# z transposed by VectorE and a trip through DRAM instead of by TensorE

## The chip, the cores and the metric

The kernel runs on one core of one Trainium2 chip. The metric is the device time of one execution in microseconds. The engines are TensorE (PE, its weight loads PEld), VectorE (DVE), ScalarE (ACT), GpSimd (POOL) and SyncE (SP), which issues every DMA of this kernel.

## What is computed

One macaron block on 1024 tokens (4 batches of 256) of width 512: half a feed-forward, a gated linear attention with 32 heads of 128, and half a feed-forward again. The attention, cut to what matters here:

```
y   = y_intra + y_inter                     # per head: [tokens, 128]
rms = sqrt(mean(y*y, -1) + 1e-5)
y   = y / rms * gnorm_w
y   = y * (gate * sigmoid(gate))            # gate = x @ Wg.T
x   = x + y.reshape(B, L, H*D) @ Wo.T
# ffn: x + 0.5 * bitlinear(bitlinear(ln(x), w_gate) * bitlinear(ln(x), w_up), w_down)
```

## The kernel before

**Stages.** The first half computes the first feed-forward and the v projection. Then `attention` runs over 8 groups g of 4 heads. Last comes the second feed-forward (`second_ffn`).

**Order.** Every engine has a list of steps (`PROLOGUE` once, `ORDER` for each g; "+" belongs to the next g, "-" to the last g only). An engine runs its list strictly in order, each step behind semaphore waits. The steps on TensorE: `R` (10 for a group) rotary products of k and q; `G` (8, one for each tile n of 128 tokens) gate product; `S` (12) scores; `Y` (8) the y product; `T` (8) transpose of z; `O` (8) output product; `N` transposes of the second feed-forward's normalized x. R, G and O are 12 matmuls of 512 columns each (three passes of hi and lo halves over four chunks), S is 3.

**The way of z.** After `Y` n, ScalarE sums squares (its `Y`), GpSimd makes 1/rms (`rinv`, its `Y`), and VectorE multiplies y, 1/rms and the gate into `z` (its `Y`, line 1262), a tile with tokens on the partitions and a ring of four. TensorE's `T` (line 1353) transposes the four heads of z against the identity into one PSUM bank, `z_bank`. ScalarE's `T` (line 1215) scales by gnorm and rounds to `z_hi`, VectorE's `T` (line 1268) makes `z_lo`, the rest. `O` n takes both as its stationary operand, head by head. They have two slots. VectorE's `X` adds the product to x.

**Banks.** `G` and `O` share two PSUM banks (`mul_bank`) in the order in which TensorE runs them; a product waits until the one two places ahead has been read. y has one bank.

**The end.** In the last group VectorE also makes the statistics (`B`), the normalization (`N`) and the low halves (`D`) of the second feed-forward's first four tiles. After the last product TensorE makes four gate products ahead of the first up product; the first of them is made in two halves of 256 columns (`inner_tensor`). The ternary weights come from DRAM in three DMAs of 1408 KB at the end of SP's list.

Of the kernel before, what the change touches and what calls it, by code (L numbers as in the profile page):

```python
# [187 lines left out]
class FeedForward:  # L188
# [143 lines left out]

    def inner_tensor(self, pe, weights_ready):
        norm = self.norm
        head_gates = self.gate_bank + self.down_bank

        def product(m, s, i, n, bank, ready, cols=slice(0, HALF), k_ready=None):

            for k in range(KT):
                if k_ready:  # L340
                    k_ready(k)
                for part, xs in enumerate((self.x_hi, self.x_lo)):
                    last = pe.matmul(bank[:, cols], self.q[m][:, k, ds(i * P, P)],  # L343
                                     xs[:, k, s * HALF + cols.start:s * HALF + cols.stop],
                                     start=k + part == 0, stop=k == KT - 1 and part == 1)
            if ready:
                last.then_inc(ready.sem, 1)
# [15 lines left out]
        pe.wait_ge(norm.lo_done.sem, norm.lo_done.now(0, HEADSTART // 2))  # L363
        product(0, 0, 0, 0, head_gates[0], None, slice(0, HALF // 2), piece)
        pe.wait_ge(norm.lo_done.sem, norm.lo_done.now(0, HEADSTART))
        product(0, 0, 0, 0, head_gates[0], self.gate_ready, slice(HALF // 2, HALF))
        for i in range(1, GATE_LEAD):
# [1111 lines left out]
```

## Time and profile before

| | us |
|---|---|
| median of 3 runs | 1066.63 (1065.44 to 1067.11) |
| the profiled execution's own time | 1065.58 |
| its span in the profile | 1063.6 |

The span is the time from the first to the last instruction that the profiler recorded; 2.0 us of the execution's own time lie around it. A matmul's recorded duration includes the time that it takes to drain, which lies beside the next one; the pace of TensorE is read from the distance between two starts. The profile has no operation that transposes on VectorE, and no weight load whose elements lie apart in memory.

### The profile page before, as it was taken

The numbers are of one execution on the slowest core, as the hardware profiler recorded it, in microseconds if no ns is written. First come the engines' busy times: TensorE is split into PE (matmuls) and PEld (weight loads), VectorE is DVE, ScalarE is ACT, GpSimd is POOL, SyncE is SP. The second block draws the span as 40 slices with busy tenths as digits, with TensorE's granted clock in tenths as the row PEclk, the third lists the DMA queues.
The fourth block names the chain that finished last, engine by engine and source line by source line (L and its number), as shares of the span: only waits on it lengthen the run. The fifth ranks groups of instructions, "written<-read, shape, count | busy, mean of one in ns | idle before, by whom it ended". The sixth has DMA issues, their size and how long they took to land.

```text
span 1063.6 us, 16037 instructions
## 1 busy us (share of the span) xinstructions
PE 1051.0 (99%) x5306; PEld 801.6 (75%) x5306; DVE 639.7 (60%) x1323; ACT 559.8 (53%) x1476; POOL 442.7 (42%) x399
## 2 busy tenths in 40 slices
PE   7999999999999999999999999999999999999999
PEld 5444578878888888888888888888888888864444
DVE  6864631577568648756864775687477568754211
ACT  6644124657457546745654674566567456524310
POOL 1444100573544537354543635454363535224320
PEclk9999999999999999999999999999999999999999
DMA  9311043521303222030222204022220205000001
GB/s 369 166 61 65 0 158 94 178 79 31 119 0 80 77 72 79 26 125 1 80 64 86 79 21 129 1 80 54 96 78 23 80 1 185 18 1 1 0 20 60
DMA packets 36808, 78.19 MB, mean 74 GB/s; under 512 B 2144, under 2 KB 27488, under 8 KB 32640
## 3 DMA queue, kind: packets, MB, share of 16 engines
q1 hardware_dynamic: 36736, 77.28, 21.8%
q8 instruction: 40, 0.66, 0.3%
q14 instruction: 32, 0.26, 0.1%
HBM read 66.52 MB, written 10.75 MB: 73 GB/s over the span
## 4 chain that ended last, share of the span: by engine, by line
PE 96%; DVE 2%; DMA 1%; ACT 0%; issue 0%; SPq 0%; ACTq 0%; DVEq 0%
PE bank_u L1291 33%; PE bank_t L1291 20%; PE bank_g L1346 8%; PE bank_d L540 7%; PE bank_u L343 7%; PE bank_d L1291 6%; PE bank_g L343 5%; PE bank_g L843 4%; PE bank_g L1353 3%; PE bank_d L343 2%; DMA raw<-in_w_gate 1%; PE bank_t L154 1%; PE bank_u L862 0%; DVE q_lo L1239 0%; DVE wq_lo L1226 0%
## 5 line engine op out<-in xcount | busy, mean ns | idle before, releaser
L1134 POOL TENSOR_TENSOR rot_sin<-rot_sin,rotary_and_mask 128x512 f32<-128x512 f32 x80 | 104.3, 1306 | 153.6 <-ACT rot_sin L1168 153.6
L1247 DVE SCALAR_TENSOR_TENSOR prob<-bank_d,stats,prob 128x128 f32<-128x128 f32 x384 | 105.6, 341 | 51.2 <-PE bank_d L1291 43.4
L1262 DVE SCALAR_TENSOR_TENSOR z<-bank_g,rinv,z 128x128 f32<-128x128 f32 x256 | 72.0, 343 | 59.3 <-POOL rinv L1151 58.5
L1291 PE MATMUL bank_u<-wo_hi,z_t_hi 128*128 128x512 f32 x256 | 103.0, 402 | 0.0
L1291 PE MATMUL bank_u<-wg_hi,ax_hi 128*128 128x512 f32 x256 | 102.8, 401 | 0.0
L1291 PE MATMUL bank_t<-ax_hi,wq_hi 128*128 128x512 f32 x256 | 101.0, 395 | 0.1
L1291 PE MATMUL bank_u<-wg_hi,ax_lo 128*128 128x512 f32 x256 | 100.1, 391 | 0.0
L1291 PE MATMUL bank_u<-wo_hi,z_t_lo 128*128 128x512 f32 x256 | 100.0, 391 | 0.0
L1291 PE MATMUL bank_t<-ax_hi,wq_lo 128*128 128x512 f32 x256 | 99.7, 390 | 0.0
L1291 PE MATMUL bank_t<-ax_lo,wq_hi 128*128 128x512 f32 x256 | 99.7, 389 | 0.0
L1291 PE MATMUL bank_u<-wg_lo,ax_hi 128*128 128x512 f32 x256 | 99.7, 389 | 0.0
L1291 PE MATMUL bank_u<-wo_lo,z_t_hi 128*128 128x512 f32 x256 | 99.6, 389 | 0.0
L1346 PEld LDWEIGHTS bank_g<-v,prob 128*128 128x128 f32 x768 | 94.8, 191 | 4.5
L1149 POOL TENSOR_TENSOR sum_eps<-sumsq,eps 128x4 f32<-128x4 f32 x64 | 13.0, 203 | 201.3 <-ACT squares L1206 201.3
L1346 PE MATMUL bank_g<-v,prob 128*128 128x128 f32 x768 | 96.0, 275 | 0.0
L1206 ACT ACTIVATE squares<-bank_g 128x128 f16<-128x128 f32 x256 | 67.2, 276 | 51.1 <-PE bank_g L1346 50.7
L496 POOL TENSOR_TENSOR inner_lo_ffn<-prod_ffn,inner_hi_ffn 128x512 f16<-128x512 f32 (+1 forms) x44 | 53.6, 1219 | 92.9 <-ACT inner_hi_ffn L404 92.9
L1167 ACT ACTIVATE rot_sin<-bank_t 64x512 f32<-64x512 f32 x80 | 47.7, 596 | 79.7 <-PE bank_t L1291 79.1
L1194 ACT ACTIVATE prob<-g_rows,stats 128x128 f32<-128x128 f32 x256 | 81.1, 398 | 9.5 <-POOL g_rows L1146 9.1
L1231 DVE TENSOR_TENSOR rot_cos<-bank_t,rotary_and_mask 128x512 f32<-128x512 f32 x80 | 54.2, 686 | 49.0 <-ACT rot_sin L1168 48.2
L1239 DVE TENSOR_TENSOR q_lo<-rot_cos,q_hi 128x512 fp32r<-128x512 f32 x64 | 66.5, 1048 | 24.5 <-ACT q_hi L1176 23.7
L450 DVE TENSOR_TENSOR prod_ffn<-bank_u,gate_ffn 128x512 f32<-128x512 f32 x44 | 30.4, 690 | 78.2 <-PE bank_u L343 68.8
(162 smaller groups left out, 2529.4 us busy)
## 6 DMA issues: line engine op xcount, KB each, us to landing
g_rows<-g_rows_dram SPq DMA_DIRECT2D x32, 512.0 KB, 5.3
raw_qo<-in_w_q SPq DMA_DIRECT2D x8, 1024.0 KB, 8.1
raw_g<-in_w_g SPq DMA_DIRECT2D x8, 1024.0 KB, 4.9
raw_qo<-in_w_o SPq DMA_DIRECT2D x8, 1024.0 KB, 4.8
ternary<-q SPq DMA_DIRECT2D x3, 1408.0 KB, 4.9
q<-ternary SPq DMA_DIRECT2D x3, 1408.0 KB, 9.4
v_by_head<-v_tiles SPq DMA_DIRECT2D x16, 256.0 KB, 2.3
v<-v_by_head SPq DMA_DIRECT2D x8, 512.0 KB, 4.9
```

The lines of the kernel that those rows point to most:

```text
L343: last = pe.matmul(bank[:, cols], self.q[m][:, k, ds(i * P, P)], xs[:, k, s * HALF + cols.start:s * HALF + cols.stop], start=k + part == 0 ...
L496: pool.tensor_tensor(self.inner_lo[part].rearrange("p a n -> p (a n)"), self.prod[:, slot, :], self.inner_hi[part].rearrange("p a n -> p ( ...
L540: last = pe.matmul(self.down_bank[slot][:, cols], inner[:, f, ds(t * P, P)], self.q[2][:, f, cols], start=f + part == 0, stop=f == FT - 1 ...
L1134: pool.tensor_tensor(rot_b[:, n % 2, :], rot_b[:, n % 2, :], sin, ALU.mult).then_inc(sin_done.sem, 1)
L1194: last = act.activation(prob[:, b % 2, m, h, :], rows, ACT.Exp, bias=bias)
L1206: last = act.activation(junk[:, h, :], y_bank[:, h * D:(h + 1) * D], ACT.Square, scale=(4.0 / D) ** 0.5, accum_out=sumsq[:, n, h:h + 1])
L1231: dve.tensor_tensor(rot_a[:, n % 2, :], rot_bank[n % 2][:, :], cos, ALU.mult).then_inc(cos_done.sem, 1)
L1239: dve.tensor_tensor(rotated(1, n), rot_a[:, n % 2, :], rotated(0, n).bitcast(F32), ALU.subtract).then_inc(qk_lo_done.sem, 1)
L1247: last = dve.scalar_tensor_tensor(out=p, in0=s_bank[n % 2][:, h * P:(h + 1) * P], scalar=dt(g, 2 * b + kc, h), in1=p, op0=ALU.mult, op1=AL ...
L1262: last = dve.scalar_tensor_tensor(out=zt, in0=y_bank[:, h * D:(h + 1) * D], scalar=rinv[:, n, h:h + 1], in1=zt, op0=ALU.mult, op1=ALU.mult)
L1291: last = pe.matmul(out, a(k)[i], b(k)[j], start=k == k_range[0] and n == 0, stop=k == k_range[-1] and n == 2)
L1346: last = pe.matmul(y_bank[:, h * D:(h + 1) * D], prob[:, b % 2, m, h, :], v[:, 2 * b + kc, :], start=m == mine[0][0], stop=m == mine[-1][0])
```

## The change

- TensorE's `T` is gone. VectorE's new step `Z` transposes z in 32x32 blocks, SBUF to SBUF, in one instruction of 512 elements a partition; its input must be ready and `O` two tiles earlier done (`slot_free`). It writes with a step of 16 bytes, so that the four heads of a token lie side by side.
- SP's new step `Z` writes the blocks (256 KB) to DRAM, and its step `T` reads them back in four DMAs of 64 KB, one for each 32 partitions, each in pieces of 512 bytes. This puts the blocks in place.
- ScalarE's and VectorE's `T` then read z from SBUF and not from PSUM. `z_hi`/`z_lo` hold the heads innermost, so that the stationary operand of `O` is `z_hi[:, slot, :, h]`: 128 elements, 16 bytes apart.
- y gets both banks of "g", and the wait of TensorE's `Y` on z goes back by one tile.
- All engine orders are written anew. `O` comes later behind its `Y` than before. ScalarE runs far more of the next group in its list.
- Two gate products of the second feed-forward (`F0`, `F1`, whole) run before the last `O`; their weights are loaded inside the last group.

**TensorE**, in the last group, at the third y product. First before: scores (`S`), the transpose of z, the y product, the first matmul of a gate product.

```order
L1291 MATMUL bank_d<-q_hi,k_hi 128x512 [waits prob_done,qk_lo_done]
L1291 MATMUL bank_d<-q_lo,k_hi 128x512
L1291 MATMUL bank_d<-q_hi,k_lo 128x512
L1353 MATMUL bank_g<-ident,z 128x128 [waits zlo_done,z_done]
L1353 MATMUL bank_g<-ident,z 128x128 x3
L1346 MATMUL bank_g<-v,prob 128x128 [waits z_done,prob_done]
L1346 MATMUL bank_g<-v,prob 128x128 x3
L1291 MATMUL bank_u<-wg_hi,ax_hi 128x512 [waits silu_done]
```

After, at the same y product: the end of a rotary product, y, scores, the next rotary product. The four transposes between scores and y are gone, and nothing of another engine stands in their place; y waits for the same two signals.

```order
L1341 MATMUL bank_t<-ax_hi,wq_lo 128x512
L1397 MATMUL bank_g<-v,prob 128x128 [waits z_done,prob_done]
L1397 MATMUL bank_g<-v,prob 128x128 x3
L1341 MATMUL bank_d<-q_hi,k_hi 128x512 [waits prob_done,qk_lo_done]
L1341 MATMUL bank_d<-q_lo,k_hi 128x512
L1341 MATMUL bank_d<-q_hi,k_lo 128x512
L1341 MATMUL bank_t<-ax_hi,wq_hi 128x512 [waits cos_done]
```

**VectorE**, at the end of the last group. `z_t_lo` is the step `T`, `xn_ffn` the normalization `N`, x<-bank_u the addition `X`. Before:

```order
L131 BN_AGGR mean_var<-bn_parts 128x2 [waits ln_stat_ffn2]
L1268 SCALAR_TENSOR_TENSOR z_t_lo<-bank_g,gnorm,z_t_hi 128x512 [waits zhi_done]
L1262 SCALAR_TENSOR_TENSOR z<-bank_g,rinv,z 128x128 [waits silu_done,rinv_done]
L1262 SCALAR_TENSOR_TENSOR z<-bank_g,rinv,z 128x128 x3
L129 BN_STATS bn_parts<-x 128x6 [waits x_added]
L131 BN_AGGR mean_var<-bn_parts 128x2 [waits ln_stat_ffn2]
L1268 SCALAR_TENSOR_TENSOR z_t_lo<-bank_g,gnorm,z_t_hi 128x512 [waits zhi_done]
L145 TENSOR_SCALAR xn_ffn_64<-x,mean_var,rstd 128x512 [waits ln_rstd_ffn2]
L145 TENSOR_SCALAR xn_ffn_65<-x,mean_var,rstd 128x512 [waits ln_rstd_ffn2]
L1276 TENSOR_TENSOR x<-bank_u,x 128x512 [waits x_added,mul_ready]
L145 TENSOR_SCALAR xn_ffn_66<-x,mean_var,rstd 128x512 [waits ln_rstd_ffn2]
L166 SCALAR_TENSOR_TENSOR xT_lo_ffn_59<-bank_t,xT_hi_ffn_58 128x4x128 [waits ln_hi_ffn2]
```

After: each z is followed at once by its block transpose, which waits for `mul_ready`, that is for an output product of TensorE, and the normalizations of the second feed-forward stand behind it.

```order
L1305 SCALAR_TENSOR_TENSOR z<-bank_g,rinv,z 128x128 [waits silu_done,rinv_done]
L1305 SCALAR_TENSOR_TENSOR z<-bank_g,rinv,z 128x128 x3
L1313 STREAM_TRANSPOSE z_t_hi_f_88<-z 128x4x4x32 [waits mul_ready,z_done]
L153 TENSOR_SCALAR xn_ffn_64<-x,mean_var,rstd 128x512 [waits ln_rstd_ffn2]
L1318 SCALAR_TENSOR_TENSOR z_t_lo<-z_t_lo_f_90,gnorm,z_t_hi 128x512 [waits zhi_done]
L1326 TENSOR_TENSOR x<-bank_u,x 128x512 [waits x_added,mul_ready]
L153 TENSOR_SCALAR xn_ffn_65<-x,mean_var,rstd 128x512 [waits ln_rstd_ffn2]
L1305 SCALAR_TENSOR_TENSOR z<-bank_g,rinv,z 128x128 [waits silu_done,rinv_done]
L1305 SCALAR_TENSOR_TENSOR z<-bank_g,rinv,z 128x128 x3
L1313 STREAM_TRANSPOSE z_t_hi_f_88<-z 128x4x4x32 [waits mul_ready,z_done]
L153 TENSOR_SCALAR xn_ffn_66<-x,mean_var,rstd 128x512 [waits ln_rstd_ffn2]
L153 TENSOR_SCALAR xn_ffn_67<-x,mean_var,rstd 128x512 [waits ln_rstd_ffn2]
```

**SP**, at the end of its list. Before, the last loads of the attention and the ternary weights:

```order
L1113 DMA g_rows<-g_rows_dram 128x4x256 [waits decay_done] x3
L990 DMA raw_qo<-in_w_o 128x2048 [waits wq_lo_done]
L1110 DMA v<-v_by_head 128x1024 [waits y_ready]
L1113 DMA g_rows<-g_rows_dram 128x4x256 [waits decay_done] x2
L1121 DMA q_49<-ternary 128x5632 [waits wo_lo_done,rot_ready,wg_lo_done,wk_lo_done]
L1121 DMA q_50<-ternary 128x5632
L1121 DMA q_51<-ternary 128x5632
```

After: a write and four reads for each tile, in turn, and the first ternary weights (q_49) between the fifth tile's reads and the sixth tile's write. The other two stand behind all of them.

```order
L1150 DMA z_blocks<-z_t_hi_f_88 128x512 [waits blocks_done]
L1155 DMA z_t_lo_f_90<-z_blocks 32x4x128 [waits z_written0]
L1155 DMA z_t_lo_f_90<-z_blocks 32x4x128 x3
L1146 DMA q_49<-ternary 128x5632 [waits rot_ready]
L1150 DMA z_blocks<-z_t_hi_f_88 128x512 [waits blocks_done]
L1155 DMA z_t_lo_f_90<-z_blocks 32x4x128 [waits z_written1]
L1155 DMA z_t_lo_f_90<-z_blocks 32x4x128 x3
L1150 DMA z_blocks<-z_t_hi_f_88 128x512 [waits blocks_done]
L1155 DMA z_t_lo_f_90<-z_blocks 32x4x128 [waits z_written0]
L1155 DMA z_t_lo_f_90<-z_blocks 32x4x128 x3
L1150 DMA z_blocks<-z_t_hi_f_88 128x512 [waits blocks_done]
```

The diff, cut to its core (left out are the two new memory helpers, the moved function `product`, whose body stays, and declarations):

```diff
+    def early_gate(self, pe, i):
+        pe.wait_ge(self.norm.lo_done.sem, self.norm.lo_done.now(0, HEADSTART))
+        self.product(pe, 0, 0, i, self.gate_bank[i], self.gate_ready)
...
 ORDER = {
     "tensor": steps(
-        "R7 S0 S1 G2 Y0 S2 S3 R8 S4 Y1 G3 R9 S5 T0 Y2 G4 T1 G5 Y3 S6 S7 O0 S8 Y4 O1 S9 T2 S10 Y5 G6 G7 T3 S11 Y6 O2 "
+        "S1 G2 S2 Y0 S3 R7 S4 Y1 G3 R8 Y2 S5 R9 G4 Y3 O0 O1 S6 S7 G5 Y4 G6 G7 R0+ S8 S9 O2 Y5 R1+ S10 R2+ O3 "
+        "S11 Y6 R3+ O4 Y7 N0- N1- G0+ R4+ O5 N2- N3- R5+ O6 F0- F1- R6+ G1+ O7 S0+"),
...
+            elif what == "F":
+                until(sp, rot_ready, g + 1, 0)
+                sp.dma_start(q[0][:, :, :].rearrange("p a b -> p (a b)"), ternary[0]).then_inc(q_loaded[0], 16)
+            elif what == "Z":
+                slot, use = z_slot(g, n)
+                until(sp, blocks_done, g, n + 1)
+                sp.dma_start(z_dram[slot, :, :], z_blocks[slot]).then_inc(z_written[slot], 16)
+            elif what == "T":
+                slot, use = z_slot(g, n)
+                sp.wait_ge(z_written[slot], 16 * use)
+                for j in range(NSQ):
+                    sp.dma_start(z_t[slot][j * SQ:(j + 1) * SQ, :].rearrange("c (i n) -> c i n", i=NSQ),
+                                 z_dram[slot, :, j * P:(j + 1) * P].rearrange("(i c) n -> c i n", i=NSQ)
+                                 ).then_inc(z_read[slot], 16)
...
             elif what == "T":
-                until(act, zt_ready, g, n + 1)
...
-                act.activation(z_hi[:, n % 2, :, :].rearrange("p h i -> p (h i)"), z_bank[:, :], ACT.Copy,
+                slot, use = z_slot(g, n)
+                act.wait_ge(z_read[slot], 16 * NSQ * use)
+                act.activation(z_hi[:, slot, :, :].rearrange("p t h -> p (t h)"), z_t[slot], ACT.Copy,
...
+            elif what == "Z":
+                slot, _ = z_slot(g, n)
+                until(dve, z_done, g, n + 1)
+                slot_free(dve, g, n)
+                dve.transpose(out=z_blocks[slot].rearrange("p (j a h) -> p j h a", j=NSQ, h=REP),
+                              in_=z[:, n % 4, :, :].rearrange("p h (j c) -> p j h c", j=NSQ)).then_inc(blocks_done.sem, 1)
...
-                until(pe, z_done, g, n)
+                until(pe, z_done, g, n - 1)
...
-            elif what == "T":
-                until(pe, z_done, g, n + 1)
-                until(pe, zlo_done, g, n)
-                for h in range(REP):
-                    last = pe.transpose(z_bank[:, h * P:(h + 1) * P], z[:, n % 4, h, :], ident[:, :])
-                last.then_inc(zt_ready.sem, 1)
...
-                three_pass(mul_bank[m % 2][:, :], lambda h: (z_hi[:, n % 2, h, :], z_lo[:, n % 2, h, :]),
+                slot, _ = z_slot(g, n)
+                three_pass(mul_bank[m % 2][:, :], lambda h: (z_hi[:, slot, :, h], z_lo[:, slot, :, h]),
...
+            elif what == "F":
+                pe.wait_ge(q_loaded[0], 16)
+                until(pe, z_done, g, NT - 1 + n)
+                ffn.early_gate(pe, n)
```

## Rows read from the trace of the kernel before

**Rows 1.** The page: busy time of each engine, its share of the span, instructions.
```profile
PE 1051.0 (99%) x5306; PEld 801.6 (75%) x5306; DVE 639.7 (60%) x1323; ACT 559.8 (53%) x1476; POOL 442.7 (42%) x399
```

**Rows 2.** Windows: one head group, and the last group (us, busy by engine, PE clock).
```profile
384.11:477.64 93.53, 93.53 (x477) 79.16 (x477) 62.55 (x136) 56.45 (x163) 45.90 (x37) 1.00 0.20 66
...
851.80:945.00 93.20, 93.20 (x488) 79.04 (x487) 67.18 (x150) 51.14 (x156) 36.60 (x39) 1.00 0.17 59
```

**Rows 3.** Groups of TensorE by shape: all transposes of z.
```profile
L1353 PE MATMUL bank_g<-ident,z 128*128 128x128 f32 x256 | 38.3, 272 | 0.0
```

**Rows 4.** Timeline of TensorE (start us, us): z transposes, and an odd y product.
```profile
511.76 1.95 PE L1346 MATMUL bank_g<-v,prob 128*128 128x128 f32 x16
513.46 0.48 PE L1291 MATMUL bank_u<-wg_hi,ax_hi 128*128 128x512 f32 x1
...
523.53 0.39 PE L1291 MATMUL bank_u<-wg_hi,ax_lo 128*128 128x512 f32 x1
523.77 0.60 PE L1353 MATMUL bank_g<-ident,z 128*128 128x128 f32 x4
524.12 0.48 PE L1291 MATMUL bank_u<-wg_hi,ax_hi 128*128 128x512 f32 x1
524.43 0.40 PE L1291 MATMUL bank_u<-wg_lo,ax_hi 128*128 128x512 f32 x1
```

**Rows 5.** Timeline of weight loads (PEld) and matmuls (PE) after a transpose.
```profile
898.25 0.19 PEld L1291 LDWEIGHTS bank_u<-wg_hi,ax_hi 128*128 128x128 f32 x1
898.28 0.48 PE L1291 MATMUL bank_u<-wg_hi,ax_hi 128*128 128x512 f32 x1
898.36 0.19 PEld L1291 LDWEIGHTS bank_u<-wg_lo,ax_hi 128*128 128x128 f32 x1
898.59 0.40 PE L1291 MATMUL bank_u<-wg_lo,ax_hi 128*128 128x512 f32 x1
```

**Rows 6.** VectorE and ScalarE: 512-column operations (q_lo: ns min/median/max).
```profile
L1239 DVE TENSOR_TENSOR q_lo<-rot_cos,q_hi x64: 681/962/1778, 209.4 to 901.8; 128x512 fp32r<-128x512 f32 x64
...
L1268 DVE SCALAR_TENSOR_TENSOR z_t_lo<-bank_g,gnorm,z_t_hi 128x512 fp32r<-128x512 f32 x64 | 47.8, 747 | 28.3 <-ACT z_t_hi L1215 27.3
...
L1215 ACT ACTIVATE z_t_hi<-bank_g,gnorm 128x512 fp32r<-128x512 f32 x64 | 44.0, 688 | 53.0 <-PE bank_g L1353 52.6
```

**Rows 7.** Timeline: y product to z, in the last group.
```profile
928.83 1.95 PE L1346 MATMUL bank_g<-v,prob 128*128 128x128 f32 x16
...
932.31 1.01 POOL L1151 TENSOR_TENSOR rinv<-sum_eps,neg_half 128x4 f32<-128x4 f32 x1
...
933.36 1.12 DVE L1262 SCALAR_TENSOR_TENSOR z<-bank_g,rinv,z 128x128 f32<-128x128 f32 x4 [1.83 <-POOL rinv L1151]
```

**Rows 8.** DMA issues (KB each, us to landing) and the time of one issue on SP (ns).
```profile
ternary<-q SPq DMA_DIRECT2D x3, 1408.0 KB, 4.9
v_by_head<-v_tiles SPq DMA_DIRECT2D x16, 256.0 KB, 2.3
...
L673 SPq DMA_DIRECT2D v_by_head<-v_tiles x16: 359/360/377, 144.5 to 192.1; - x16
```

**Rows 9.** Start of the first group: TensorE's wait; ScalarE and VectorE ahead of it.
```profile
PE bank_d L1291 <- DVE q_lo L1239: 2.2, 1, 2.2
...
206.97 1.92 ACT L1080 ACTIVATE wo_hi<-raw_qo 128x2048 fp32r<-128x2048 f32 x1 [2.01 <-DMA raw_qo<-in_w_o]
216.36 0.60 ACT L1167 ACTIVATE rot_sin<-bank_t 64x512 f32<-64x512 f32 x1 [2.06 <-PE bank_t L1291]
...
218.25 2.90 DVE L1239 TENSOR_TENSOR q_lo<-rot_cos,q_hi 128x512 fp32r<-128x512 f32 x2 [2.13 <-ACT q_hi L1176]
```

**Rows 10.** Timeline of TensorE: the first gate product of the second FFN.
```profile
944.27 0.27 PE L343 MATMUL bank_g<-xT_hi_ffn,q 128*128 128x256 f16 x1
...
945.85 0.28 PE L343 MATMUL bank_g<-xT_hi_ffn,q 128*128 128x256 f16 x1 [0.54 <-DVE xT_lo_ffn L166]
...
946.74 0.38 PE L343 MATMUL bank_g<-xT_hi_ffn,q 128*128 128x512 f16 x1
```

More of the change, by code:

```diff
@@ L331, in pairs, with product @@
             single(i, FT + i, (FT + i) % 2)
+    def product(self, pe, m, s, i, bank, ready, cols=slice(0, HALF), k_ready=None):
+        for k in range(KT):
+            if k_ready:
+                k_ready(k)
+            for part, xs in enumerate((self.x_hi, self.x_lo)):
+                last = pe.matmul(bank[:, cols], self.q[m][:, k, ds(i * P, P)],
+                                 xs[:, k, s * HALF + cols.start:s * HALF + cols.stop],
+                                 start=k + part == 0, stop=k == KT - 1 and part == 1)
+        if ready:
+            last.then_inc(ready.sem, 1)
+    def early_gate(self, pe, i):
+        pe.wait_ge(self.norm.lo_done.sem, self.norm.lo_done.now(0, HEADSTART))
+        self.product(pe, 0, 0, i, self.gate_bank[i], self.gate_ready)
     def inner_tensor(self, pe, weights_ready):
@@ L335, in inner_tensor @@
         head_gates = self.gate_bank + self.down_bank
[L337 to L347, printed above, removed]
         def head_gate(i):
@@ L352, in head_gate @@
                 pe.wait_ge(self.gate_copied.sem, self.gate_copied.now(0, i - GATE_LEAD + 1))
-            product(0, 0, i, i, head_gates[i % GATE_LEAD], self.gate_ready)
+            self.product(pe, 0, 0, i, head_gates[i % GATE_LEAD], self.gate_ready)
         def piece(k):
-            if not self.first:
-                return
             if k < KT - 1:
@@ L361, in piece @@
                 weights_ready(pe, 0, 0)
[L363 to L367, printed above, removed]
+        if self.first:
+            pe.wait_ge(norm.lo_done.sem, norm.lo_done.now(0, HEADSTART // 2))
+            self.product(pe, 0, 0, 0, head_gates[0], None, slice(0, HALF // 2), piece)
+            pe.wait_ge(norm.lo_done.sem, norm.lo_done.now(0, HEADSTART))
+            self.product(pe, 0, 0, 0, head_gates[0], self.gate_ready, slice(HALF // 2, HALF))
+        for i in range(1 if self.first else EARLY_GATES, GATE_LEAD):
             if self.first and i == 2:
@@ L1024, in attention @@
     z = sb("z", [P, 4, REP, D])
-    z_hi, z_lo = sb("z_t_hi", [P, 2, REP, P], F32R), sb("z_t_lo", [P, 2, REP, P], F32R)
+    (z_hi, z_blocks), (z_lo, z_t) = (both(n, [P, NZ, P, REP], f"{n}_f32") for n in ("z_t_hi", "z_t_lo"))
+    z_blocks, z_t = ([a[:, n, :, :].rearrange("p t h -> p (t h)") for n in range(NZ)] for a in (z_blocks, z_t))
     g_rows = place("g_rows", [P, 2, REP, L], F32, GATE)
@@ L1118, in sync @@
             until(sp, lo_done[name], KVH, 0)
-        until(sp, rot_ready, KVH, 0)
-        for m in range(3):
+        for m in range(1, 3):
             sp.dma_start(q[m][:, :, :].rearrange("p a b -> p (a b)"), ternary[m]).then_inc(q_loaded[m], 16)
@@ L1261, in vector @@
                     zt = z[:, n % 4, h, :]
-                    last = dve.scalar_tensor_tensor(out=zt, in0=y_bank[:, h * D:(h + 1) * D],
+                    last = dve.scalar_tensor_tensor(out=zt, in0=y_bank[n % 2][:, h * D:(h + 1) * D],
                                                     scalar=rinv[:, n, h:h + 1], in1=zt,
```

81 lines of the change are left out of this document (48 added, 33 removed), and 10 rows, old and new, of the table ORDER.

## The prediction, made before the changed kernel ran

> **What bounds the kernel now.** I read the busy times first: TensorE is busy for 99% of the span, the next engine for 60% [rows 1]. A busy TensorE need not be at its peak, so I looked at the stretches. One head group takes 93.5 us, and TensorE is busy in all of it, at the full clock (1.00, which is 2.4 GHz); VectorE works 62.6 us of it [rows 2]. The other groups of the steady stage look the same, and the last one has no hole either [rows 2]. So in the attention an instruction off TensorE's list is time off the run, and an instruction on another engine costs nothing until TensorE waits for it. In the timeline a 512-column matmul starts 0.227 us after the one before it where nothing intervenes; the recorded 0.39 us is not the price. With the four transposes in between, 523.53 to 524.43 holds what should take two such steps, 0.454 us [rows 4]. Its 0.90 us are the transposes' 0.35 us of starts plus 0.09 us by which the first matmul behind them is late. **One T costs 0.445 us.**
>
> **The sum.** Made against the profiled execution, 1065.6 us (its span of 1063.6 and 2.0 around it), which is 1.0 under the median of 1066.6.
>
> *T removed.* 256 transposes [rows 3], 64 T of 0.445 us: **-28.5 us**. Nothing replaces them on TensorE.
>
> *Strided weights of O.* 768 loads now read 128 elements 16 bytes apart; no load before does. What is hidden can be read behind a transpose: the second load starts 0.11 us after the first (898.25, 898.36), and its matmul 0.23 us after that [rows 5]. A packed load therefore holds the load path for some 0.11 us of the 0.227 us that its predecessor's matmul gives it. It may take twice as long before TensorE slows. I take 0 us: the lower bound is 0, and the upper bound has no row (a rival, below). For the page on this stride: the Trainium skill, in "Advanced Engine Details and Errata", section "Memory Cachelines", says that SBUF lines are 16 bytes, and that one access for each line is penalized, with no factor. By a factor of two the sum would still stand; only above two would the page speak against the change.
>
> *VectorE.* It gains 64 block transposes, 512 elements in SBUF each. Nearest rows: z_t_lo at 0.75 us from below, 0.68 us (the fastest q_lo) as the floor, 1.78 us (the slowest q_lo, beside GpSimd work) as the ceiling [rows 6]; I take the median q_lo, 0.96, since it is SBUF to SBUF with the same columns. z_t_lo itself now reads SBUF and goes from 0.75 to the same 0.96. Per group 8 x (0.96 + 0.21) = 9.4 us, so VectorE does 62.6 + 9.4 = 72 us in a group of 90. It is covered by TensorE as a whole; whether at each place, is the next item. The skill's "VectorE: DVE Perf Modes", section "The three transpose paths", gives 311 ns for a 128x128 bf16 block transpose; four of these would be 1.24 us, inside my ends.
>
> *The trip.* From the end of a y product to z it takes 934.48 - 930.78 = 3.7 us [rows 7]. Then, in a row: transpose 0.96; write of 256 KB, 2.3 us to landing (v_by_head has the same size and pieces of 512 bytes); four issues on SP, the last 3 x 0.36 = 1.1 us behind the first, and 2.3 for its landing [rows 8]; z_hi 0.69 [rows 6]; z_lo 0.96. From the transpose on that is 8.3 us, 12.0 from y's end. Between y and O the new order puts, in steps of TensorE (R, G, O 12 x 0.227 = 2.72; S 0.68; Y 1.79, as 1.70 and 0.09 of lateness [rows 4], or half of it): at least 16.7 us (Y1 to O1). The ring of two binds harder: transpose n waits for O n-2. The tightest is O7: O5's end to O7 is R, O, R, G = 10.9 us against 8.3. And on VectorE transpose 7, which waits for O5, stands before z_lo of tile 6, which O6 needs: after O5 there is one R (2.72 us) to cover some 0.4 of signal, 0.96 and 0.96, 2.3 us. The cover is 0.4 us. With the transpose at its ceiling it is gone, and each us over costs 1 us a group. SP's weight loads (1 MB) stand between trips too, but where 10 us or more are spare. Seven groups: **+2 us** (0 to 8).
>
> *The last group.* There the fillers (R, G of the next group) are missing. Counting from its first S: O2 ends at 45.0, so transpose 4 ends at 46.4, its data land at 51.9, z_lo 4 is there at 53.6, and O4, due at 51.8, waits 1.8 us. SP then issues q_49, 1408 KB, 4.9 us for that size [rows 8], ahead of tile 5's write at 52.6; that write lands near 57 and z_lo 5 is there near 61.8. N1 stands behind it and an addition on VectorE, and TensorE has N1 before O5: O5 starts at 63.5, due 60.0 even after the first wait. Transpose 7 waits for O5's end, and N2, N3 and z_lo 6 stand behind it: O6 starts at 70.2 where it was due at 67.1. Then F0 and F1 cover the last trip. 1.8 + 3.5 + 3.1 and about 1 at F0 and O7: **+9 us** (4 to 14; the lower end if q_49 does not delay the write and VectorE is quick).
>
> *Start of the attention.* TensorE waits 2.2 us for q_lo there. VectorE waited for q_hi, and ScalarE made it only after the swap of a rotary product that TensorE had not finished, with wo_hi (1.92 us) ahead of that [rows 9]. The new list has K4 and K5 before R6, and W3 later. S0 comes one R earlier, but q_lo 5 some 5 us earlier: **-2 us** (-2.2 to +1).
>
> *Early gates.* Before, the halves took 944.27 to 946.74 = 2.47 us with a hole of 0.54; the second half alone took 946.74 - 945.85 = 0.89 us [rows 10]. Whole, F0 takes at most twice that, 1.78 us: **-0.7 us**. The second y bank costs nothing: y did not wait for it before.
>
> Sum: -28.5 + 2 + 9 - 2 - 0.7 = -20.2, so 1045.4 us for an execution like the profiled one. Against a median that lay 1.0 higher I say **1046 us**.
>
> **The rivals.**
> (a) *The strided load is dear* (slower than before). Place: the 768 loads of O. Up to 0.22 us a load there is no cost; the gain of 20.2 us is eaten at 26 ns more each, a load path of 0.25 us, 2.3 times the packed one. At three times (0.33 us) it costs 768 x 0.10 = 79 us, 1125 us. For it: no row shows such a read, and it is one line an element. Against it: half of the cadence is free [rows 5]. 9%. The skill's page on the memory lines, above, is the rule that would bring this about.
> (b) *The ring of two becomes the bound in every group.* Transposes and z_lo near 1.8 us, or trips 3 us longer because they queue behind weight loads: O6 and O7 wait 1 to 2 us in each of 7 groups, and the tail grows to 14. -31.2 + 12 + 14 = -5, 1060 us. For it: the cover of 0.4 us, q_lo up to 1.78 [rows 6]. Against: GpSimd is half idle [rows 2]. 13%.
> (c) *The tail is covered.* If writes land in 1.5 us and the block transpose takes 0.7, the last group loses 3 us or less: 1065.6 - 31.2 + 3 = 1037 us, or 1035 to 1039. For it: VectorE has 15 us or more idle in the group. Against: the waits behind O2, O3 and O5 are set by the list, whatever the price. 18%.
> (d) *The change does nothing*: the trip makes TensorE wait about as long as the transposes took, 1063 to 1068. 3%.
>
> **How the numbers follow.** The forecast (1040 to 1054 alone) holds 57%, the rest as above. The time is that of the likeliest case. The range goes from (c)'s low end to (b)'s time: 1034 to 1060 leaves out (a), (d) and the edges. Faster by over 0.2% (2.1 us, about what a measurement of this kernel can tell from no change): 57 + 18 + 12 of (b) = 87%; within it 4% ((d), a rest of (b)); slower 9%.
>
> **What the profile of the changed kernel would show.** A group of 90 us or a little less with TensorE without a hole: T and the cover are right; holes in front of the sixth or seventh O, with z_lo as the releaser: (b). Starts of O's matmuls 0.227 us apart: the strided load is hidden; wider: (a). STREAM_TRANSPOSE near 0.96 us; the write near 2.3 us. In the last group holes of 2 to 3 us before O4, O5 and O6; no hole: (c). No wait of 2.2 us in the first group. The prediction is wrong if a weight load takes over 0.22 us, or if the last group is covered.

## The result, and the profile after

| | us |
|---|---|
| before, measured beside the change (4 runs) | 1066.87 (1065.44 to 1067.23) |
| after (4 runs) | 1053.47 (1051.71 to 1054.11) |
| ratio | 0.9874, 95% interval 0.9857 to 0.9891 |
| profiled execution of after, its span | 1053.42, 1051.5 |

The kernel is 13.4 us faster; 20 were forecast. The time lies in the range of 1034 to 1060; the likeliest case was 1046. Between the two profiled executions, on which the account below is made, the difference is 12.2 us.

The busy times of the page (to compare with [rows 1]): 264 matmul instructions fewer, and TensorE is no longer busy all the time.

```profile
PE 1034.9 (98%) x5042; PEld 816.4 (78%) x5042; DVE 669.0 (64%) x1387; ACT 560.3 (53%) x1476; POOL 432.6 (41%) x399
```

The same windows as in [rows 2], one group of the steady stage and the last one. Columns: busy us of TensorE, its weight loads, VectorE, ScalarE and GpSimd, then the granted clock, the DMA share and GB/s.

```profile
389.86:480.62 90.76, 90.76 (x445) 80.65 (x445) 65.87 (x143) 56.56 (x162) 44.31 (x38) 1.00 0.35 114
843.70:934.46 90.76, 83.07 (x396) 71.23 (x396) 63.78 (x144) 43.15 (x142) 32.01 (x37) 0.94 0.34 106
```

The reader is to see two things. The steady group has no hole and full clock, so the trip is wholly covered, but it takes 90.76 us, not 93.54 less eight times 0.445 (89.98). And the last group has 7.7 us of holes and a mean clock of 0.94. VectorE does 3.3 us more in a steady group than before and not the 9.4 forecast: the transposes add 8.9 us, but other operations got shorter beside them (q_lo 1.05 to 0.69 us in the mean). No run isolates why.

Groups of the same trace for the weight loads of O and the new and changed operations of z (mean ns of one ahead of the second bar; [rows 6] has z_lo and z_hi before):

```profile
L1341 PEld LDWEIGHTS bank_u<-wo_hi,z_t_lo 128*128 128x128 f32 x256 | 79.4, 310 | 0.6
...
L1313 DVE STREAM_TRANSPOSE z_t_hi_f<-z 128x512 f32<-128x512 f32 x64 | 71.1, 1111 | 44.4 <-PE bank_u L1341 43.8
L1318 DVE SCALAR_TENSOR_TENSOR z_t_lo<-z_t_lo_f,gnorm,z_t_hi 128x512 fp32r<-128x512 f32 x64 | 50.2, 785 | 21.4 <-ACT z_t_hi L1258 21.4
L1258 ACT ACTIVATE z_t_hi<-z_t_lo_f,gnorm 128x512 fp32r<-128x512 f32 x64 | 46.1, 721 | 85.3 <-DMA z_t_lo_f<-z_blocks 85.3
```

Before, the same load took 188 ns:

```profile
L1291 PEld LDWEIGHTS bank_u<-wo_hi,z_t_lo 128*128 128x128 f32 x256 | 48.0, 188 | 10.5
```

The transfers (KB each, us to landing), to compare with [rows 8]:

```profile
z_blocks<-z_t_hi_f SPq DMA_DIRECT2D x64, 256.0 KB, 2.1
z_t_lo_f<-z_blocks SPq DMA_DIRECT2D x256, 64.0 KB, 2.1
```

The last group, from TensorE's timeline: the four starts with a hole ahead (in brackets, with the releaser).

```profile
906.58 0.60 PE L1341 MATMUL bank_u<-wo_hi,z_t_hi 128*128 128x512 f32 x1 [1.19 <-DVE z_t_lo L1318]
...
916.42 1.11 PE L162 MATMUL bank_t<-ident,xn_ffn 128*128 128x128 f32 x4 [4.16 <-DVE xn_ffn L153]
917.18 0.77 PE L1341 MATMUL bank_u<-wo_hi,z_t_hi 128*128 128x512 f32 x1
...
922.02 0.40 PE L1341 MATMUL bank_u<-wo_hi,z_t_lo 128*128 128x512 f32 x1
923.98 1.11 PE L162 MATMUL bank_d<-ident,xn_ffn 128*128 128x128 f32 x8 [1.56 <-DVE xn_ffn L153]
925.78 0.79 PE L1341 MATMUL bank_u<-wo_hi,z_t_hi 128*128 128x512 f32 x1 [0.69 <-DVE z_t_lo L1318]
```

They are O4, N1, N2 and O6. O5 starts at 917.18 and its twelfth matmul at 922.02: 0.44 us a step where 0.235 is usual. The windows show why:

```profile
914.00:916.00 2.00, 0.00 (x0) 0.00 (x0) 1.46 (x3) 2.00 (x10) 0.31 (x2) 0.79 0.15 44
916.00:922.00 6.00, 5.58 (x15) 4.60 (x16) 1.49 (x5) 1.23 (x3) 0.90 (x1) 0.50 0.10 30
...
926.00:928.00 2.00, 2.00 (x5) 1.63 (x6) 2.00 (x4) 0.00 (x0) 0.00 (x0) 0.50 0.36 97
```

The granted clock is 0.50, the lower of its two levels (1.2 GHz), in all of O5 and most of O6; the first fall lies inside the hole of 4.2 us, the second behind the hole of 1.6. What ended the large hole, from the chain of work that ended last:

```profile
904.19 1.12 DVE z_t_hi_f L1313
...
905.33 5.14 DMA z_blocks<-z_t_hi_f
...
911.80 1.96 DMA z_t_lo_f<-z_blocks
...
913.79 0.73 ACT z_t_hi L1258
```

Tile 5's write, issued 2 us behind q_49, takes 5.1 us to land instead of 2.1, as the prediction had it.

### The profile page after: what moved, and what is told of

It reads as the page before. It is cut to its first block, busy times and chain, and to the rows that moved or that the text cites. A ratio compares the mean times of both kernels' runs of the same rounds, so it can differ in the third digit from the quotient of the medians.

```text
span 1051.5 us, 15829 instructions
## 1 busy us (share of the span) xinstructions
PE 1034.9 (98%) x5042; PEld 816.4 (78%) x5042; DVE 669.0 (64%) x1387; ACT 560.3 (53%) x1476; POOL 432.6 (41%) x399
## 4 chain that ended last, share of the span: by engine, by line
PE 95%; DVE 2%; DMA 2%; issue 1%; SPq 0%; ACT 0%; DVEq 0%; ACTq 0%
PE bank_u L1341 34%; PE bank_t L1341 20%; PE bank_g L1397 8%; PE bank_d L553 7%; PE bank_u L348 7%; PE bank_d L1341 6%; PE bank_g L348 6%; PE bank_g L856 4%; PE bank_d L348 2%; DMA raw<-in_w_gate 1%; PE bank_t L162 1%; DMA z_blocks<-z_t_hi_f 0%; PE bank_u L875 0%; DVE xn_ffn L153 0%; DVE wq_lo L1269 0%
## 5 line engine op out<-in xcount | busy, mean ns | idle before, releaser
L1180 POOL TENSOR_TENSOR rot_sin<-rot_sin,rotary_and_mask 128x512 f32<-128x512 f32 x80 | 109.0, 1363 | 127.5 <-ACT rot_sin L1214 127.5
L1341 PE MATMUL bank_u<-wo_hi,z_t_hi 128*128 128x512 f32 x256 | 105.9, 414 | 1.9 <-DVE z_t_lo L1318 1.9
L1341 PE MATMUL bank_u<-wo_lo,z_t_hi 128*128 128x512 f32 x256 | 103.1, 403 | 0.0
L1341 PE MATMUL bank_u<-wo_hi,z_t_lo 128*128 128x512 f32 x256 | 102.7, 401 | 0.0
L1313 DVE STREAM_TRANSPOSE z_t_hi_f<-z 128x512 f32<-128x512 f32 x64 | 71.1, 1111 | 44.4 <-PE bank_u L1341 43.8
L1258 ACT ACTIVATE z_t_hi<-z_t_lo_f,gnorm 128x512 fp32r<-128x512 f32 x64 | 46.1, 721 | 85.3 <-DMA z_t_lo_f<-z_blocks 85.3
L1341 PEld LDWEIGHTS bank_u<-wo_hi,z_t_hi 128*128 128x128 f32 x256 | 79.3, 310 | 4.9 <-issue 2.2
L1341 PEld LDWEIGHTS bank_u<-wo_lo,z_t_hi 128*128 128x128 f32 x256 | 79.7, 311 | 0.5
L1341 PEld LDWEIGHTS bank_u<-wo_hi,z_t_lo 128*128 128x128 f32 x256 | 79.4, 310 | 0.6
```

The costliest lines, as they stand in the source:

```text
L1180: pool.tensor_tensor(rot_b[:, n % 2, :], rot_b[:, n % 2, :], sin, ALU.mult).then_inc(sin_done.sem, 1)
L1258: act.activation(z_hi[:, slot, :, :].rearrange("p t h -> p (t h)"), z_t[slot], ACT.Copy, scale=gnorm[:, 0:1]).then_inc(zhi_done.sem, 1)
L1313: dve.transpose(out=z_blocks[slot].rearrange("p (j a h) -> p j h a", j=NSQ, h=REP), in_=z[:, n % 4, :, :].rearrange("p h (j c) -> p j h c" ...
L1341: last = pe.matmul(out, a(k)[i], b(k)[j], start=k == k_range[0] and n == 0, stop=k == k_range[-1] and n == 2)
```

## The experiments

Ratios are to the kernel before, measured beside each (medians 1065.6 to 1067.0). "The changed kernel" is at 1053.47 us. Holes and clocks are those of one profiled execution of each. Runs 9 to 12 were measured on another chip than 1 to 8, so between these two sets ratios are compared too.

**1. The stride alone, taken away.** The products get wrong elements of z; waits and work are the same.

```diff
-    lambda h: (z_hi[:, slot, :, h], z_lo[:, slot, :, h])
+    lambda h: [a[:, slot, :, :].rearrange("p t h -> p (t h)")[:, h * P:(h + 1) * P] for a in (z_hi, z_lo)]
```

> The changed kernel, with O's stationary operands read as four packed pieces of 128 elements of the same tiles instead of 128 elements 16 bytes apart (so each product takes the wrong elements of z; everything else, waits included, is the same). A group of the changed kernel takes 90.77 us where the transposes alone should have left 93.54 - 8 x 0.445 = 89.98. Theory: the missing 0.8 us a group is the strided weight load: loads go back from 310 to 188 ns, O's matmuls from 0.235 to 0.227 us apart, a group to about 90.0 us, and the run is 6 us shorter (1047.4, ratio 0.994). Rival: the 0.8 us is contention of the trip's transfers or waits too short to show as holes; then loads get shorter but the run stays within 1 us of the changed kernel, 1053.

Measured: 1044.53 us, ratio 0.9797 (0.9784 to 0.9811). Loads are back at 189 ns:

```profile
L1341 PEld LDWEIGHTS bank_u<-wo_hi,z_t_lo 128*128 128x128 f32 x256 | 48.3, 189 | 10.2
```

O's matmuls start 0.2268 us apart (mean of some 600 steps; 0.2353 in the changed kernel), and a steady group takes 89.71 us. The stride costs 90.77 - 89.71 = 1.06 us a group, 8.5 us over eight, 8.9 by the medians. The theory holds and was too small, because it used 0.445 us for a T: 93.54 - 89.71 = 3.83 us for eight is **0.48 us**. That difference holds the new order too: fewer products of O start late behind a short matmul.

**2. The stride alone, put into the kernel before.**

```diff
-    lambda h: (z_hi[:, n % 2, h, :], z_lo[:, n % 2, h, :])
+    lambda h: [... .rearrange("p (i s) -> p i s", s=REP)[:, :, h] for a in (z_hi, z_lo)]
```

> The kernel before, with one part of the change alone: O's stationary operands are read 16 bytes apart (wrong elements of z; the transposes on TensorE stay). Theory: the stride costs what the changed kernel lost, 0.8 us a group: 6 to 6.5 us more than before, 1073, ratio 1.006, with loads of 310 ns and O's matmuls 0.235 us apart. Rival: the loss in the changed kernel comes from the trip or its order: same as before, 1067.

Measured: 1076.95 us, ratio 1.0099 (1.0084 to 1.0115), 10.1 us more, loads of 310 to 313 ns. The rival is out: the stride costs without any trip. It costs more than 768 wider steps of 0.0085 us, 6.5: the second O matmul after a y product, a T or an N is also later. From TensorE's timeline of that kernel, then of the kernel before:

```profile
539.30 0.60 PE L1291 MATMUL bank_u<-wo_hi,z_t_hi 128*128 128x512 f32 x1
539.74 0.40 PE L1291 MATMUL bank_u<-wo_lo,z_t_hi 128*128 128x512 f32 x1
```

```profile
534.34 0.48 PE L1291 MATMUL bank_u<-wo_hi,z_t_hi 128*128 128x512 f32 x1
534.66 0.40 PE L1291 MATMUL bank_u<-wo_lo,z_t_hi 128*128 128x512 f32 x1
```

The second matmul comes 0.44 us after the first with the stride, 0.32 without: the load is 0.12 us longer, and behind short matmuls nothing hides that. In this order 35 of the 64 products stand behind such a short one, which is some 4 us; with the 6.5 that makes 10.7 for the 10.1 measured. In the changed kernel it is 11 of 64.

**3. A step of 8 bytes instead of 16**, in the changed kernel, again with wrong elements.

```diff
+    lambda h: [... .rearrange("p (b i s) -> p b i s", b=2, s=2)[:, h // 2, :, h % 2] for a in (z_hi, z_lo)]
```

> The changed kernel, with O's stationary operands read 8 bytes apart instead of 16, from the same tiles (wrong elements of z, same waits). If the load pays for each 16-byte piece of memory that it touches, it touches half as many: a load about half way between 188 and 310 ns or lower, and a run between 1047.4 and 1053.5, near 1050. Rival: any step other than packed costs the same (no two elements are taken at once unless they are neighbours): 310 ns and 1053.5 us as the changed kernel.

Measured: 1048.87 us, ratio 0.9837 (0.9823 to 0.9850). By the medians half of the price is left, as expected; but these medians hold the last group's clock too, and by the steady group (90.43 us) 0.72 of the stride's 1.06 us are still paid. The load is recorded with 197 ns, nearly as packed, and the steps are 0.2333 us apart. So packed, 8 and 16 bytes give 188, 197 and 310 ns and 0.2268, 0.2333 and 0.2353 us. "Any step costs the same" is out.

This run also tells what the price is not. Behind a y product, where nothing holds a load back, the distance of two loads shows how long one holds the load path. It is 0.11 us packed (as in [rows 5], behind a transpose), 0.12 at 8 bytes and 0.21 to 0.22 at 16. First 8 bytes, then 16:

```profile
241.91 0.20 PEld L1341 LDWEIGHTS bank_u<-wo_hi,z_t_hi 128*128 128x128 f32 x1
242.03 0.20 PEld L1341 LDWEIGHTS bank_u<-wo_lo,z_t_hi 128*128 128x128 f32 x1
```

```profile
242.13 0.31 PEld L1341 LDWEIGHTS bank_u<-wo_hi,z_t_hi 128*128 128x128 f32 x1
242.35 0.34 PEld L1341 LDWEIGHTS bank_u<-wo_lo,z_t_hi 128*128 128x128 f32 x1
```

At 8 bytes the path is half empty and the step is already 0.0065 us wider, three quarters of what 16 bytes cost. So a full load path is not what widens the step at 8 bytes, and can explain the last quarter at 16 at most. What the cause is stays open.

**4. q_49 loaded early.** In the list of SP:

```diff
-    ... Q0+ Z2 R3 T2 Z3 T3 Z4 R0+ T4 F0- Z5 T5 ...
+    ... Q0+ F0- Z2 R3 T2 Z3 T3 Z4 R0+ T4 Z5 T5 ...
```

> The changed kernel, with the 1408 KB load of q_49 issued before tile 2's write in the last group, in a stretch of 10 us in which the queue is idle, instead of ahead of tile 5's write. Theory: that load delayed tile 5's write (5.1 us to landing instead of 2.1) and with it z_lo 5, N1 behind it and O5: the hole of 4.2 us before N1 shrinks by 3, the clock falls for a shorter time or not at all there, and the run is 3 to 5 us shorter, 1049. Rival: the hole is set by the order on VectorE, where N1 stands behind z_lo 5, and by the trip itself; less than 1.5 us is won, 1052.

Measured: 1046.85 us, ratio 0.9826 (0.9812 to 0.9840); 6.6 us less than the changed kernel, more than expected. The last group's holes:

```profile
906.67 0.60 PE L1341 MATMUL bank_u<-wo_hi,z_t_hi 128*128 128x512 f32 x1 [1.48 <-DVE z_t_lo L1318]
913.35 0.66 PE L162 MATMUL bank_t<-ident,xn_ffn 128*128 128x128 f32 x4 [0.99 <-DVE xn_ffn L153]
918.52 1.11 PE L162 MATMUL bank_d<-ident,xn_ffn 128*128 128x128 f32 x8 [1.56 <-DVE xn_ffn L153]
920.32 0.59 PE L1341 MATMUL bank_u<-wo_hi,z_t_hi 128*128 128x512 f32 x1 [0.69 <-DVE z_t_lo L1318]
```

The hole before N1 goes from 4.16 to 0.99, and in this execution the clock stays at 1.00 throughout the group. So about 3 us of the gain are the hole and 3.5 the clock. The place of that one load was half of the last group's cost of 13.3 us (account below). The clock's part is not certain in every execution: in experiment 9 it fell behind the same holes.

**5. The holes filled, nothing else changed.** H16 is 16 matmuls into a free bank of scores between N0 and N1, H6 is 6 ahead of N2.

```diff
-    ... Y7 N0- N1- G0+ R4+ O5 N2- N3- ...
+    ... Y7 N0- H16- N1- G0+ R4+ O5 H6- N2- N3- ...
```

> The changed kernel, with products that nobody reads put into two holes of the last group: 16 matmuls of 512 columns (3.6 us at 0.227) between N0 and N1, where TensorE waits 4.2 us, and 6 (1.4 us) before N2, where it waits 1.6. No wait is shortened. Theory: the granted clock falls to 0.50 because TensorE stood still; with the holes filled it stays at 1.00, O5 takes 2.8 us instead of 4.9 and O6 2.8 instead of 4.4, and the run is 3.5 us shorter although it does more work: 1050.0. Rival: the clock falls there for another reason, or the holes are needed as they are; then the run is the same or 0.5 us longer, 1053.5 to 1054.

Measured: 1050.37 us, ratio 0.9847 (0.9834 to 0.9861): 3.1 us shorter with 22 matmuls more. The window that was at 0.50 before is at full clock:

```profile
914.00:918.00 4.00, 3.29 (x17) 2.54 (x16) 1.94 (x4) 2.53 (x11) 1.52 (x2) 1.00 0.34 113
918.00:922.00 4.00, 4.00 (x18) 3.35 (x16) 2.27 (x6) 1.03 (x2) 0.00 (x0) 1.00 0.04 11
```

The clock here depends on the holes and not on what O5 does, and its price in the changed kernel is these 3 us and more. But a hole of several us need not lower it. In experiment 1 TensorE waited 3.15 us before N1, and the clock was 1.00 in the 6 us from there:

```profile
909.38 0.66 PE L162 MATMUL bank_t<-ident,xn_ffn 128*128 128x128 f32 x4 [3.15 <-DVE xn_ffn L153]
```

```profile
909.00:915.00 6.00, 4.07 (x22) 3.21 (x23) 3.57 (x9) 1.26 (x2) 1.19 (x1) 1.00 0.13 39
```

There it had fallen before, behind a hole of 1.9 us.

**6. Each block transpose made twice** (the second behind a wait for the first).

```diff
+                twice[0] += 1
+                dve.transpose(out=z_blocks[slot]...).then_inc(twice_done, 1)
+                dve.wait_ge(twice_done, twice[0])
                 dve.transpose(out=z_blocks[slot]...).then_inc(blocks_done.sem, 1)
```

> The changed kernel, with each block transpose on VectorE made twice (the second on the same data, after the first): 1.1 us more on the path of each z tile and 8.9 us more of VectorE's time in each group. In the trace of the changed kernel z_lo 6 ends 0.8 us ahead of O6 in a steady group. Theory (ring of two, transpose 7 ahead of z_lo 6 on VectorE): the 0.8 us are used up and O6 waits 0.3 to 0.5 us in each of 7 groups, 3 us; the last group, which waits already, grows by 2 to 3: 1059, a group of 91.1 us. Rival: VectorE's 25 idle us of a group take it up, groups stay at 90.77 and only the last one grows: 1056.

Measured: 1070.18 us, ratio 1.0034 (1.0021 to 1.0046). Both expected numbers were far too low. Seven steady groups take 91.85 to 93.98 us, 2 us more than 90.77 in the mean. TensorE's waits for VectorE in the product banks (us in total, times, longest; O and gate products):

```profile
PE bank_u L1346 <- DVE z_t_lo L1323: 6.0, 8, 1.7
...
PE bank_u L1346 <- DVE x L1331: 3.8, 6, 1.0
PE bank_u L1346 <- DVE z L1299: 1.6, 3, 1.0
```

In the changed kernel z_lo 6 is ready 0.8 us ahead of O6, and 1.1 us more should have cost 0.3 to 0.5 us of a group there. But VectorE's list is also behind elsewhere: TensorE waits for its additions (`x`) and its silu (`z` L1299), which free a bank and stand behind the transposes. One more microsecond for each z tile on VectorE loses the whole change.

**7 and 8. The order of the last group**, alone and with q_49 early. VectorE and TensorE do N0 to N3 before z_lo 5 and O5 (ScalarE's list follows).

```diff
-vector: ... Z6 N0- T5 X4 N1- C3+ G0+ Y7 L2+ Z7 N2- N3- D0- T6 D1- ...
+vector: ... Z6 N0- N1- N2- N3- T5 X4 C3+ G0+ D0- D1- Y7 L2+ Z7 T6 ...
-tensor: ... Y7 N0- N1- G0+ R4+ O5 N2- N3- R5+ O6 ...
+tensor: ... Y7 N0- N1- N2- N3- G0+ R4+ O5 R5+ O6 ...
```

> The changed kernel, with another order in the last group alone: VectorE makes xn of tiles 1 to 3 right behind that of tile 0, ahead of z_lo 5; TensorE transposes all four (N0 to N3) before O5, and z_lo 6 has nothing between it and transpose 7 but the additions it needs. q_49 stays ahead of tile 5's write. Theory: N1 to N3 (1.8 us) fill part of the hole before O5, the hole before N2 is gone, O6 starts earlier by 2; but O5 still waits for z_lo 5, late by 3 for q_49, and the clock still falls: 3 us shorter, 1050.5. Rival: the order sets the holes and the late write would have been hidden: 6 us shorter, 1047.5.

Measured: 1049.44 us, ratio 0.9838 (0.9824 to 0.9852), 4.0 less than the changed kernel and nearer to the theory. The holes before N1 and N2 are gone, and O5 still waits 2.4 us for z_lo 5 and O6 1.9 for z_lo 6.

> The changed kernel with both: q_49 loaded before tile 2's write, and the order of the last group as in the run with the order alone. With the load alone the run took 1046.85 us, with holes of 1.5, 1.0, 1.6 and 0.7 us left. Theory: the orders take away the last three of these: 1043.8, TensorE waits only before O4 (1.5). Rival: a ring of two sets O5 and O6 whatever the order; the holes move to O5 and O6 and nothing is won over 1046.85.

Measured: 1047.24 us, ratio 0.9814 (0.9800 to 0.9828): nothing won over q_49 alone. The profile shows the holes gathered into two,

```profile
907.22 0.60 PE L1341 MATMUL bank_u<-wo_hi,z_t_hi 128*128 128x512 f32 x1 [1.06 <-DVE z_t_lo L1318]
...
919.34 0.60 PE L1341 MATMUL bank_u<-wo_hi,z_t_hi 128*128 128x512 f32 x1 [1.87 <-DVE z_t_lo L1318]
```

and the clock low in O6 behind the second (windows of the same kernel):

```profile
920.00:922.00 2.00, 2.00 (x7) 1.71 (x7) 0.99 (x2) 0.00 (x0) 0.00 (x0) 0.61 0.17 60
922.00:924.00 2.00, 2.00 (x6) 1.22 (x6) 0.00 (x0) 0.00 (x0) 0.00 (x0) 0.54 0.79 182
```

Of 4.7 us of holes 2.9 are left, and what that wins, O6 at half clock gives back (4.7 us for it instead of 3.2). Nothing is won, as the rival had it, though the holes stand at O4 and O6 and not at O5.

**9. The early gates put behind O7** (from the kernel with q_49 early).

```diff
-tensor: ... O6 F0- F1- R6+ G1+ O7 S0+
+tensor: ... O6 R6+ G1+ O7 F0- F1- S0+
```

> The run with q_49 moved (1046.85 us), and the first two gate products of FFN2 behind O7 instead of ahead of it. Theory: ahead of O7 they cover the last trip, about 3.5 us from O6's end to z_lo 7; behind it O7 waits for what they covered, 3 us, and more for a lower clock: 1050 to 1052. Rival: z_lo 7 is there by then: 1047.

Measured: 1050.42 us, ratio 0.9852 (0.9839 to 0.9866), 3.6 more than with them early by the medians, 2.8 by the ratios; the time is in the theory's range. O7 waits 1.5 us for z_lo 7 and not the 3 expected, and O6 runs in a window with a mean clock of 0.62 (a part at 0.50), behind the same holes behind which it ran at 1.00 in experiment 4. From its timeline and its windows:

```profile
926.90 0.59 PE L1341 MATMUL bank_u<-wo_hi,z_t_hi 128*128 128x512 f32 x1 [1.53 <-DVE z_t_lo L1318]
```

```profile
920.00:924.00 4.00, 3.34 (x8) 2.78 (x9) 2.91 (x5) 0.67 (x3) 0.00 (x0) 0.62 0.40 96
```

So the clock's fall is not fixed by holes of this size. These are two orders and two chips, one execution each, and they do not tell what decides it; a part of the 3.6 us may be this fall and not the gates.

**10 to 12. z reordered on its way, so that the loads are packed.** The trip lands in the z tile it came from; ScalarE and VectorE read it there 16 bytes apart and write z_hi and z_lo packed by head. On ScalarE `G7` moves behind `T3`.

```diff
-    act.activation(z_hi[:, slot, :, :].rearrange("p t h -> p (t h)"), z_t[slot], ACT.Copy,
+    act.activation(per_head(z_hi[:, slot, :, :]), as_read(z_t[n % 4]), ACT.Copy,
-    until(act, blocks_done, g, n - 3)
+    until(act, zlo_done, g, n - 3)
```

> The changed kernel, with O's stationary operands packed and right: the trip lands in the z tile that it came from, ScalarE and VectorE read it 16 bytes apart there and write z_hi and z_lo packed by head, and the tanh of tile n + 4 waits for z_lo n. Packed pieces with wrong elements gave 1044.53 us. Theory: the stride costs nothing on ScalarE and VectorE, and packed loads give the same here: 1044.5, a group of 89.7. Rival: z_hi and z_lo get slower by the stride (0.3 us or more each) or the tanh waits, and the thin cover of a z tile is used up, as with two transposes: 1049 or more.

Measured: 1048.66 us (1046.67 to 1053.19), ratio 0.9839 (0.9817 to 0.9861): at the rival's number.

> The run before this one, with q_49 loaded before tile 2's write in the last group. Theory: the two gains have their own places and add up: 1044.5 less 5 to 6.6 us, 1039. In the packed run the clock fell less in the last group, so a part of the 6.6 is gone already. Rival: O's shorter products leave the trip less cover, and the last group gives 2 of it back: 1041.

Measured: 1043.91 us, ratio 0.9790 (0.9776 to 0.9803), the fastest of this study that leaves nothing out, but only 2.9 us better than the early q_49 with the stride left in (3.8 by the ratios), and 3 to 5 us above both expected numbers. Groups of the first of the two:

```profile
L1322 DVE SCALAR_TENSOR_TENSOR z_t_lo<-z,gnorm,z_t_hi 128x512 fp32r<-128x512 f32 x64 | 83.9, 1311 | 22.8 <-ACT z_t_hi L1262 22.2
L1262 ACT ACTIVATE z_t_hi<-z,gnorm 128x512 fp32r<-128x512 f32 x64 | 78.3, 1223 | 72.0 <-DMA z<-z_blocks 71.6
```

The stride is paid there instead: z_lo takes 1.31 us instead of 0.79 in the mean (medians 1.13 and 0.74), z_hi 1.22 instead of 0.72. TensorE's loads are packed, and one group in each run takes the 89.7 us of experiment 1; the others take 89.9 to 91.8. TensorE waits for z_lo and z in a few places, which fits the thin cover; no run separates it.

The last run starts from the one at 1043.91 us. Tiles 4 to 7 of the last group have blocks of their own, xn and its transposes come before O5, and F0 and F1 before O6:

```diff
-    slot_free(dve, g, n)
-    dve.transpose(out=z_blocks[slot]...
+    if g < KVH - 1 or n < 4:
+        slot_free(dve, g, n)
+    dve.transpose(out=blocks(g, n)...
```

> As the run before this one, and in the last group tiles 4 to 7 have blocks of their own in SBUF and DRAM, so no transpose waits for O two tiles back; xn and the transposes of all four tiles come before O5, and F0 and F1 before O6. Theory: what is left of holes in the last group is the ring of two: 4.7 us of holes in the run with q_49 alone go to 1 or less: 1035. Rival: z7 or z_lo 5 is late anyway, since ScalarE's square of y7 stands behind z_hi 5 and the trip takes 8 us: holes of 2 to 4 remain, 1038.

Measured: 1045.77 us, ratio 0.9812 (0.9798 to 0.9825). Theory and rival both missed by 8 us or more: it is not faster than the run that it starts from (1043.91). The waits before O4 to O6 shrink, but F0 waits 2.1 us for xT_lo_ffn and O7 1.9 for z_lo 7: 5.8 us of holes are left where 2 to 4 was the rival's number. VectorE is busy 4.9 us of every 5 from 900 to 915, so its list is the likely bound there; that is argued, no run shows it.

## Why the prediction was right, and where it missed

The account, on the profiled executions, with what stood in the sum:

| | forecast | measured |
|---|---|---|
| T removed | -28.5 | -30.6 |
| strided loads | 0 | +8.5 |
| stalls in seven groups | +2 | 0 |
| last group | +9 | +13.3 |
| start of the attention | -2 | about -2.2 |
| early gates | -0.7 | -1.1 |
| sum | -20.2 | -12.1 (profiled: -12.2) |

*T removed.* Right; 0.48 us each rather than 0.445, the new order included (experiment 1).

*Strided weights.* **This is the step that failed.** The prediction read from [rows 5] that a load holds the path for 0.11 us of 0.227, and concluded that it may take twice as long before TensorE slows: 0 us. The load did stay under that line, 0.21 to 0.22 us behind a y product, and TensorE slowed all the same: 8.5 us, or 11 ns for each of the 768 loads. Most of it, 768 x 0.0085 = 6.5 us, is a wider step, and at 8 bytes three quarters of the widening are there with the path half empty (experiment 3). So room on the load path was the wrong measure; why a strided operand slows the matmuls is open. Another 1.3 us are at the 11 products behind short matmuls, where the whole 0.12 us show: the prediction took the 0.227 us of a long matmul for every load. Some 0.7 us are left unassigned. Rival (a) had the direction (26 ns more a load would have eaten the gain). Of the prediction's own signs two came out against it: a load is recorded with over 0.22 us (0.31), and O's starts are wider than 0.227.

By the Trainium skill, "Advanced Engine Details and Errata", section "Memory Cachelines", lines of 16 bytes with one access each are penalized. The load's record agrees, with 188 ns packed, 197 with two elements a line and 310 with one; and experiments 10 to 12 show it on VectorE (0.79 to 1.31 us) and ScalarE (0.72 to 1.22) for 16-byte reads. It does not give the matmuls' wider step at 8 bytes.

*VectorE and the trip.* The block transpose took 1.11 us for the 0.96 assumed, z_lo 0.79 for 0.96, the write 2.1 for 2.3, the reads 2.1 for 2.3. Where nothing of another tile stands between (tile 7), the path from the transpose on is 8.0 us for the 8.3 forecast; at the other tiles of a steady group it is 9 to 14, with waits in between on SP, ScalarE or VectorE that cost TensorE nothing. The block transpose writes with its 16-byte step in every run, so none tells how much of the 1.11 us is that step. No steady group waits. The cover of 0.4 us at O6 is 0.8 in the trace; that it is thin was right. Rival (b) did not come true, but experiment 6 shows how near it is: 1.1 us more for each transpose costs 2 us a group, more than the 1 us for each us that was given.

*The last group.* The holes are the forecast ones but for their sizes: O4 1.2 (1.8), O5's through N1 4.2 (3.5), N2 with O6 1.6 + 0.7 (3.1), nothing at F0 and O7. That is 7.6 of holes, in the range. Not forecast were the first matmuls behind each hole and each short one, late by 0.1 to 0.3 and about 1.7 us together, and the half clock, about 4 us (O5 2.3, O6 1.4, the transposes 0.3). The cause of the large hole was named right: q_49 ahead of tile 5's write, whose move wins 6.6 us. That a hole may cost the clock behind it was in no term of the sum.

*The start.* The wait of [rows 9] is gone. From the first rotary product to the first O it is 50.6 us for 49.9 of matmuls and gaps; before 58.2 for 54.9. So 3.3 us were lost before and 0.7 after; 2.2 of the difference are the wait.

*Early gates.* The stretch behind the last O is 4.6 us shorter, and F0 and F1 take 3.5 ahead of it: -1.1. Of that 0.4 is N3, which only moved ahead of the last O; the gates themselves won the 0.7 forecast. They also cover the last trip; behind O7 they would cost 3.6 us (experiment 9).

So the direction was right, and so were the removed T, the covered trip and the place of the holes. The sum was 8 us too good: 8.5 for the stride and 4.3 for the last group, less 2.1 for T, 2 for stalls and 0.6 for start and gates. That the time lies in the range is in part luck: its upper end, 1060, was set by rival (b), which did not happen, and what filled it, the stride at 0 and the half clock, was not in the sum.

## What to carry to other kernels

Room on a path does not make a longer operation free: here a strided stationary operand slowed the matmuls while the load path was half empty. Try the access pattern alone, as in experiment 2, before a whole change is built on it, and count the places where the matmul ahead is short. In an order that is one long list, what is taken off the bound engine comes back where the list ends and fillers are missing, so look first there, and ask of every large transfer what stands behind it on the queue. And a hole on TensorE of a few microseconds costs itself and, in some executions, half the clock of what comes next; even products that nobody reads can then pay (experiment 5). Whether spread holes are cheaper than one of the same sum is not shown: 4.7 us in four holes and 2.9 in two took the same time.
